# A recommendation model's forward pass on one core: transposes in one run, biases from ScalarE's queue, an early activation and products of zeros

## The chip, the core and the metric

The kernel runs on one core of one Trainium2 chip, in float32. The time is device microseconds of that core. The engines are TensorE (PE in the rows; PEld is its weight loads), VectorE (DVE), ScalarE (ACT), GpSimd (POOL) and SyncE (SP, which here only starts transfers).

## What is computed

512 samples, 13 dense numbers each and one index into each of 26 tables of 12,500 rows of 128 numbers:

```python
x = relu(dense_x @ bot_w0.T + bot_b0)          # 13 -> 512
x = relu(x @ bot_w1.T + bot_b1)                # -> 256
x = relu(x @ bot_w2.T + bot_b2)                # -> 128
ly = vmap(lambda W, idx: W[idx])(emb_W, lS_i)  # 26 rows for each sample
T = concatenate([x[:, None, :], transpose(ly, (1, 0, 2))], axis=1)
Z = einsum('bid,bjd->bij', T, T)               # 27 x 27 pair products
R = concatenate([x, Z[:, _LI, _LJ]], axis=1)   # lower triangle: 351 of them
z = relu(R @ top_w0.T + top_b0)                # 479 -> 1024, "layer 0"
z = relu(z @ top_w1.T + top_b1)                # 1024 -> 1024, "layer 1"
p = sigmoid(z @ top_w2.T + top_b2)             # -> 1
```

## The kernel before

The bottom MLP runs once for all 512 samples, features on partitions: four matmuls of 13 rows (L375), eight of 128 (L381, 16 passes, since a float32 matmul shows as two) and two (L387). ScalarE and VectorE take turns with bias and relu (L222, L290). Behind it 16 blocks of 32 samples follow.

A block m goes through these stages. Every PE stage is written out in program order in the loop at L392, and each engine works through its own list in the order in which it is written.

- **Rows.** POOL gathers 128 embedding rows with each indirect DMA (L215, `rows`); an even block takes 7 (the seventh is shared with the next block), an odd one 6. The whole list of 104 waits only for the indices that VectorE works out at the start, never for a consumer.
- **Row transposes** (L351, `embeddings`), 128x128: four in the first half `(m, 0)`, three (even block) or two (odd block) in the second `(m, 1)`. ScalarE copies the first half to `vecs` (L230), VectorE the second (L321, L323; in an even block also the bottom MLP's output, L326).
- **Pair products** (L404, `zb`), 32 matmuls of 26 columns. ScalarE copies them (L255).
- **Layer 0**: the part of x (L414), two rounds of transposes that bring the products onto partitions (L424, L433, copied by both engines), and the rest (L443). ScalarE applies relu into `h0` (L265).
- **Hidden transposes** (L454, `ht`), two; ScalarE copies them to `h0_t` (L236). There is one such buffer.
- **Layer 1** (L367, `layer1`) in eight chunks of four 256-column matmuls on 32-column tiles. Block m's chunks are spread over block m+1, to fill PE while other engines copy. `HELD` says how many chunks are done at each of six places. VectorE adds the bias and forms the last layer's dot product (L310, L312) of block m-2, behind its row copy of block m.

The last block's layer 1 stands alone at the end (L458), then a tiny matmul (L461), the sigmoid (L269) and the store. The wait for h_t is in `layer1` at its first chunk. The tile of all loads is started by SyncE in one list: indices, `bot_a`, `bot_c`, `bot_b` (the biases), `w0x`, `w0z`, four pieces of `w1`, `rest`.

Of the kernel before, what the change touches and what calls it, by code (L numbers as in the profile page):

```python
# [7 lines left out]
ACT = mybir.ActivationFunctionType  # L8
ALU = mybir.AluOpType

P = 128
B = 512
# [4 lines left out]
Q = 32  # L17
S = P // Q
BLOCKS = B // Q
# [19 lines left out]
HC = H // P  # L39
NJ = H // S  # L40
NI = NJ // P
# [3 lines left out]
KCS = [(i, j) for i in range(NI) for j in range(S)]  # L45
HELD = (0, 2, 3, 5, 6, 7, 8)


def program(nc, idx, bot_first, bot_biases, bot_rest, top_w0x_t, top_w0z_t, top_w1_t, top_rest, emb, out):
    with ExitStack() as ctx:  # L50
        def sb(name, shape, dt=F32):
            return ctx.enter_context(nc.sbuf_tensor(name, shape, dt))
# [4 lines left out]
        def sem(name):  # L57
            return ctx.enter_context(nc.semaphore(name))

        idx_raw = sb("idx_raw", [P, PAIRS * GP], I32)  # L60
        idx_neg = sb("idx_neg", [P, PAIRS * GP], I32)
# [7 lines left out]
        bot_b = sb("bot_b", [P, C0 + C1 + 1])  # L69
# [18 lines left out]
        h0 = sb("h0", [P, NJ])  # L88
        h0_t = sb("h0_t", [P, NI, S, Q])
        h1 = sb("h1", [P, NJ])  # L90
# [43 lines left out]
        probs_done = sem("probs_done")  # L134

        idx_step = sem("idx_step")
        base_scaled = sem("base_scaled")
# [43 lines left out]
        @block.sync  # L181
        def _(sp):
            sp.dma_start(idx_raw[:, :], idx).then_inc(idx_in, 16)
            sp.dma_start(bot_a[:, :], bot_first).then_inc(bot0_in, 16)
            sp.dma_start(bot_c[:, :], bot_rest).then_inc(bot2_in, 16)
            sp.dma_start(bot_b[:, :], bot_biases).then_inc(bot1_in, 16)
            sp.dma_start(w0x[:, :], top_w0x_t).then_inc(w0x_in, 16)
            sp.dma_start(w0z.rearrange("p c n -> p (c n)"), top_w0z_t).then_inc(w0z_in, 16)
            n = HC // W1_DMAS
            for i in range(W1_DMAS):  # L190
                sp.dma_start(w1[:, i * n:(i + 1) * n, :].rearrange("p c n -> p (c n)"), top_w1_t[:, i * n * H:(i + 1) * n * H])\
                    .then_inc(w1_in[i], 16)
            sp.dma_start(rest[:, :], top_rest).then_inc(rest_in, 16)
            sp.wait_ge(probs_done, 1)
            sp.dma_start(out.rearrange("(t p) o -> t (p o)", p=Q), probs[:, :]).then_inc(out_done, 16)
            sp.wait_ge(out_done, 16)
# [23 lines left out]
        def _(act):  # L220
# [11 lines left out]
            def high(m):  # L232
                act.wait_ge(ht_mm, m + 1)
                if m > 0:
                    act.wait_ge(l1_mm, m)
                nc.scalar.activation(h0_t.rearrange("p i j u -> p (i j u)"), ht[:, 0:NI * P], ACT.Copy)\  # L236
                    .then_inc(ht_act, 1)

            act.wait_ge(bot1_in, 16)
            act.wait_ge(bot_mm, 1)  # L240
# [8 lines left out]
            for m in range(BLOCKS):  # L249
                if m > 0:  # L250
                    embeddings(m)
                act.wait_ge(z_mm, m + 1)
# [10 lines left out]
                if m > 0:  # L263
                    act.wait_ge(ht_mm, m)
                nc.scalar.activation(h0[:, :], l0[:, 0:NJ], ACT.Relu).then_inc(h0_act, 1)  # L265
                high(m)
            act.wait_ge(rest_in, 16)
# [4 lines left out]
        @block.vector  # L272
        def _(dve):
            dve.wait_ge(base_set, 2 * S)
            nc.vector.tensor_scalar(idx_base[:, :], idx_base[:, :], ROWS, None, ALU.mult).then_inc(base_scaled, 1)
# [68 lines left out]
        def _(pe):  # L344
# [9 lines left out]
            def layer1(m, first, end):  # L354
                if m < 0:
                    return
                for at in range(first, end):
# [8 lines left out]
                    for n in range(S):  # L366
                        last = nc.tensor.matmul(l1[m % 2][n * Q:(n + 1) * Q, 0:NJ], h0_t[:, i, j, :],  # L367
                                                w1[:, c, n * NJ:(n + 1) * NJ], start=(at == 0), stop=(at == HC - 1))
                if end == HC:
                    last.then_inc(l1_mm, 1)  # L370

            pe.wait_ge(bot0_in, 16)
            for i, b in enumerate((zb, rr, ht, l0)):
                q = slice(i * Q, i * Q + DENSE)
                nc.tensor.matmul(b[:, :], bw0[q, :], dense_sb[q, :], start=True, stop=True).then_inc(bot_mm, 1)  # L375
            pe.wait_ge(bot2_in, 16)
            for i, b in enumerate(l1):
# [12 lines left out]
            last.then_inc(bot_mm, 1)  # L390

            for m in range(BLOCKS):  # L392
                embeddings(m, 1)
                layer1(m - 1, HELD[0], HELD[1])
                pe.wait_ge(em_act, m + 1)
# [10 lines left out]
                last.then_inc(z_mm, 1)  # L406
                layer1(m - 1, HELD[1], HELD[2])

# [18 lines left out]
                last.then_inc(ra_mm, 1)  # L427
                layer1(m - 1, HELD[2], HELD[3])

# [4 lines left out]
                last.then_inc(rb_mm, 1)  # L434
                layer1(m - 1, HELD[3], HELD[4])

# [8 lines left out]
                last.then_inc(l0_mm, 1)  # L445
                layer1(m - 1, HELD[4], HELD[5])
                if m < BLOCKS - 1:
# [7 lines left out]
                last.then_inc(ht_mm, 1)  # L455
                layer1(m - 1, HELD[5], HELD[6])

            layer1(BLOCKS - 1, 0, HC)  # L458
            pe.wait_ge(fold_step, 2)
# [55 lines left out]
```

## Time and profile before

| | us |
|---|---|
| median of 3 runs | 169.09 (167.89 to 170.09) |
| the profiled execution | 167.63 |
| its span | 165.7 |
| PE busy | 148.9 (90%) |
| PE weight loads | 85.7 (52%) |
| POOL busy | 101.0 (61%) |
| ACT busy | 43.7 (26%) |
| DVE busy | 39.0 (24%) |

The span runs from the first to the last instruction in the trace; 1.9 us of the time lie around it. A row of the timeline gives a start, a duration, an engine and a line, and in brackets how long the engine had been idle and what ended that. Matmuls are pipelined, so durations of neighbours overlap and distances between starts say what a group costs. A timeline row such as "x8" merges eight passes, which is four matmuls.

### The profile page before, as it was taken

The numbers are of one execution on the slowest core, as the hardware profiler recorded it, in microseconds if no ns is written. First come the engines' busy times: TensorE is split into PE (matmuls) and PEld (weight loads), VectorE is DVE, ScalarE is ACT, GpSimd is POOL, SyncE is SP. The second block draws the span as 40 slices with busy tenths as digits, with TensorE's granted clock in tenths as the row PEclk, the third lists the DMA queues.
The fourth block names the chain that finished last, engine by engine and source line by source line (L and its number), as shares of the span: only waits on it lengthen the run. The fifth ranks groups of instructions, "written<-read, shape, count | busy, mean of one in ns | idle before, by whom it ended". The sixth has DMA issues, their size and how long they took to land.

```text
span 165.7 us, 6803 instructions
## 1 busy us (share of the span) xinstructions
PE 148.9 (90%) x3078; PEld 85.7 (52%) x3078; DVE 39.0 (24%) x140; ACT 43.7 (26%) x103; POOL 101.0 (61%) x118
## 2 busy tenths in 40 slices
PE   0599958999999999999999999999999999999880
PEld 0144435656565656555556656565656565656340
DVE  2300321213030403132223222221204040404210
ACT  0411323232231403132222232323223141414103
POOL 6777777777777777777777777777777720000000
PEclk9999999999999999999999999999999999999996
DMA  4999993221222122212122212222222210000000
GB/s 132 377 402 381 407 369 72 51 63 51 51 58 60 48 55 66 51 48 65 52 52 58 56 48 64 54 51 56 58 51 53 59 38 4 4 0 6 4 0 1
DMA packets 4973, 14.85 MB, mean 90 GB/s; under 512 B 2129, under 2 KB 2129, under 8 KB 4305
## 3 DMA queue, kind: packets, MB, share of 16 engines
q0 software_dynamic: 3328, 6.82, 16.3%
q1 hardware_dynamic: 1616, 7.60, 12.1%
q8 instruction: 24, 0.39, 1.0%
q14 instruction: 5, 0.03, 0.1%
HBM read 14.41 MB, written 0.00 MB: 87 GB/s over the span
## 4 chain that ended last, share of the span: by engine, by line
PE 86%; ACT 7%; issue 2%; DMA 2%; DVE 1%; ACTq 0%; SPq 0%; DVEq 0%
PE l L367 39%; PE l L443 13%; PE zb L404 7%; PE em L351 6%; PE l L381 6%; PE l L414 4%; ACT h_t L236 4%; PE rr L433 3%; PE rr L424 3%; PE ht L454 2%; DMA bot_a<-in_bot_first 2%; PE zb L375 1%; PE zb L387 1%; ACT L269 1%; ACT L222 1%
## 5 line engine op out<-in xcount | busy, mean ns | idle before, releaser
L215 POOL DMA_INDIRECT rows<-in_emb,idx_all x104 | 98.5, 947 | 31.9 <-issue 31.4
L367 PE MATMUL l<-w,h_t 128*32 128x256 f32 x1024 | 76.9, 384 | 2.8 <-ACT h_t L236 2.2
L367 PEld LDWEIGHTS l<-w,h_t 128*32 128x32 f32 x1024 | 29.8, 109 | 18.3 <-ACT h_t L236 6.8
L443 PE MATMUL l<-w0z,r 126*32 126x256 f32 (+1 forms) x384 | 23.7, 379 | 0.4 <-DVE r L338 0.4
L321 DVE COPY vecs<-em 128x256 f32<-128x256 f32 x16 | 6.8, 426 | 58.0 <-PE em L351 58.0
L351 PE MATMUL em<-ident,rows 128*128 128x128 f32 x104 | 18.2, 288 | 0.0
L351 PEld LDWEIGHTS em<-ident,rows 128*128 128x128 f32 x104 | 11.0, 141 | 13.0 <-issue 13.0
L265 ACT ACTIVATE h<-l 128x256 f32<-128x256 f32 x16 | 6.1, 384 | 41.1 <-PE l L443 41.1
L404 PEld LDWEIGHTS zb<-vecs 128*32 128x32 f32 x1024 | 13.5, 109 | 5.3 <-issue 2.6
L443 PEld LDWEIGHTS l<-w0z,r 126*32 126x32 f32 (+1 forms) x384 | 11.1, 109 | 10.0 <-DVE r L338 3.9
L404 PE MATMUL zb<-vecs 128*32 128x26 f32 x1024 | 14.8, 194 | 1.1 <-issue 0.9
L255 ACT ACTIVATE zs<-zb 128x208 f32<-128x208 f32 x16 | 8.9, 553 | 25.9 <-PE zb L404 25.9
L414 PE MATMUL l<-w0x,x_t 128*32 128x256 f32 x128 | 12.6, 379 | 0.0
L333 DVE COPY feat<-rr 24x124 f32<-24x124 f32 x16 | 4.5, 281 | 32.9 <-PE rr L424 32.9
L236 ACT ACTIVATE h_t<-ht 128x256 f32<-128x256 f32 x16 | 6.1, 384 | 22.5 <-PE l L367 22.0
L381 PE MATMUL l<-bx,bot_c 128*128 128x512 f32 x16 | 9.2, 742 | 2.2 <-ACT bx L222 2.2
L230 ACT ACTIVATE vecs<-em 128x512 f32<-128x512 f32 x16 | 10.1, 629 | 4.0 <-PE em L351 4.0
L424 PEld LDWEIGHTS rr<-ident,zs 128*24 128x24 f32 x288 | 6.0, 102 | 5.8 <-ACT zs L255 5.8
L433 PEld LDWEIGHTS rr<-ident,feat 24*126 24x126 f32 x64 | 5.1, 136 | 7.0 <-ACT feat L261 3.8
L310 DVE TENSOR_TENSOR h<-l,rest 128x256 f32<-128x256 f32 x16 | 6.7, 416 | 6.5 <-PE l L367 6.5
L381 PEld LDWEIGHTS l<-bx,bot_c 128*128 128x128 f32 x16 | 3.8, 242 | 8.4 <-issue 8.4
L424 PE MATMUL rr<-ident,zs 128*24 128x32 f32 (+8 forms) x288 | 7.4, 214 | 0.6 <-ACT zs L255 0.5
(50 smaller groups left out, 78.5 us busy)
## 6 DMA issues: line engine op xcount, KB each, us to landing
w<-in_top_w_t SPq DMA_DIRECT2D x4, 1024.0 KB, 15.5
rows<-in_emb,idx_all POOLq DMA_INDIRECT x104, 3.2
w0z<-in_top_w0z_t SPq DMA_DIRECT2D x1, 1536.0 KB, 10.0
bot_c<-in_bot_rest SPq DMA_DIRECT2D x1, 640.0 KB, 5.2
w0x<-in_top_w0x_t SPq DMA_DIRECT2D x1, 512.0 KB, 5.7
bot_a<-in_bot_first SPq DMA_DIRECT2D x1, 320.0 KB, 3.1
rest<-in_top_rest SPq DMA_DIRECT2D x1, 256.5 KB, 20.4
idx_raw<-in_idx SPq DMA_DIRECT2D x1, 52.0 KB, 1.9
```

Of the source, the lines that this page charges most:

```text
L215: nc.gpsimd.indirect_dma_start(rows[:, c, :], None, emb, bass.IndirectOffsetOnAxis(idx_all[:, c:c + 1], 0))\
L230: nc.scalar.activation(em_dst(m, 0), em_src(0), ACT.Copy).then_inc(em_act, 1)
L236: nc.scalar.activation(h0_t.rearrange("p i j u -> p (i j u)"), ht[:, 0:NI * P], ACT.Copy)\
L255: nc.scalar.activation(zs[:, 1:NF, :].rearrange("p f g -> p g f"), zb[:, 0:GB * TABLES].rearrange("p (g f) -> p g f", f=TABLES), ACT.Copy) ...
L351: last = nc.tensor.transpose(em[h][:, j * P:(j + 1) * P], rows[:, c, :], ident[:, :])
L367: last = nc.tensor.matmul(l1[m % 2][n * Q:(n + 1) * Q, 0:NJ], h0_t[:, i, j, :], w1[:, c, n * NJ:(n + 1) * NJ], start=(at == 0), stop=(at = ...
L381: last = nc.tensor.matmul(b[:, :], bw1[:, c, i * P:(i + 1) * P], bx0[:, c, :], start=(c == 0), stop=(c == C0 - 1))
L404: last = nc.tensor.matmul(zb[s * Q:(s + 1) * Q, g * TABLES:(g + 1) * TABLES], v, v[:, 1:NF], start=True, stop=True)
L414: nc.tensor.matmul(l0[j * Q:(j + 1) * Q, 0:NJ], x_t[:, m * Q:(m + 1) * Q], w0x[:, j * NJ:(j + 1) * NJ], start=True, stop=False)
L424: last = nc.tensor.matmul(ra_out(a)[:, :, INSIDE[k]:INSIDE[k] + COUNT[k]], zs[:, FC * k:FC * (k + 1), :], ident_s[:, :, 0:COUNT[k]], start ...
L433: last = nc.tensor.transpose(rb[0:KZ, s * M:(s + 1) * M], feat[:, s, :], ident[0:M, 0:M])
L443: last = nc.tensor.matmul(l0[j * Q:(j + 1) * Q, 0:NJ], r[0:k, c, :, :], w0z[0:k, c, j * NJ:(j + 1) * NJ], start=False, stop=(c == FC - 1))
```

## The change

- A tile of zeros, `warm`, is set by VectorE first of all. PE multiplies it with itself, two matmuls of 512 columns before the bottom MLP and one behind its first layer; the result is overwritten later. ScalarE applies one relu to a column of it ahead of its first wait for data.
- The biases and `bot_c` are started from ScalarE's queue and not from SyncE's.
- The second half of the row transposes moves from the head of block m+1 to directly behind the hidden transposes of block m. Layer 1 of block m is now done in block m+1 (five chunks, the places are 1, 3, 4, 5) and its last three chunks in block m+2, ahead of the pair products.
- `h0_t` has two buffers. ScalarE copies the first half of the next block's rows between relu and the copy of the hidden transposes, and no longer behind it.

```diff
-HELD = (0, 2, 3, 5, 6, 7, 8)
+AFTER_Z, AFTER_RA, AFTER_RB, AFTER_L0 = 1, 3, 4, 5
...
-        h0_t = sb("h0_t", [P, NI, S, Q])
+        h0_t = [sb(f"h0_t{i}", [P, NI, S, Q]) for i in range(2)]
...
-            sp.dma_start(bot_c[:, :], bot_rest).then_inc(bot2_in, 16)
-            sp.dma_start(bot_b[:, :], bot_biases).then_inc(bot1_in, 16)
...
                 act.wait_ge(ht_mm, m + 1)
-                if m > 0:
-                    act.wait_ge(l1_mm, m)
...
+                if m > 1:
+                    act.wait_ge(l1_mm, m - 1)
...
+            act.dma_start(bot_b[:, :], bot_biases).then_inc(bot1_in, 16)
+            act.dma_start(bot_c[:, :], bot_rest).then_inc(bot2_in, 16)
+            act.wait_ge(warm_set, 1)
+            nc.scalar.activation(first_act[:, :], warm[:, 0:1], ACT.Relu)
...
+            nc.vector.memset(warm[:, :], 0.0).then_inc(warm_set, 1)
...
+            def warm_up(count):
+                for _ in range(count):
+                    nc.tensor.matmul(em[0][:, :], warm[:, 0:P], warm[:, :], start=True, stop=True)
+
+            pe.wait_ge(warm_set, 1)
+            warm_up(2)
             pe.wait_ge(bot0_in, 16)
...
+            warm_up(1)
             pe.wait_ge(bot2_in, 16)
...
+            embeddings(0, 1)
             for m in range(BLOCKS):
-                embeddings(m, 1)
-                layer1(m - 1, HELD[0], HELD[1])
+                layer1(m - 2, AFTER_L0, HC)
...
-                layer1(m - 1, HELD[1], HELD[2])
+                layer1(m - 1, 0, AFTER_Z)
...
-                layer1(m - 1, HELD[5], HELD[6])
-
+                if m < BLOCKS - 1:
+                    embeddings(m + 1, 1)
+
+            layer1(BLOCKS - 2, AFTER_L0, HC)
             layer1(BLOCKS - 1, 0, HC)
```

PE's list around the end of a steady block (an even one, so that an odd one follows), before; `em` are row transposes, `ht` the hidden ones, `l<-w,h_t` layer 1, `l<-w0z,r` layer 0 and `zb` the pair products:

```order
L443 MATMUL l<-w0z,r 32x256 x12
L367 MATMUL l<-w,h_t 32x256 x4
L351 MATMUL em<-ident,rows 128x128 x4
L454 MATMUL ht<-ident,h 128x128 x2
L367 MATMUL l<-w,h_t 32x256 x4
L351 MATMUL em<-ident,rows 128x128 x2
L367 MATMUL l<-w,h_t 32x256 x8
L404 MATMUL zb<-vecs 32x26 x32
L367 MATMUL l<-w,h_t 32x256 x4
```

The same place after:

```order
L456 MATMUL l<-w0z,r 32x256 x12
L373 MATMUL l<-w,h_t 32x256 x4
L357 MATMUL em<-ident,rows 128x128 x4
L467 MATMUL ht<-ident,h 128x128 x2
L357 MATMUL em<-ident,rows 128x128 x2
L373 MATMUL l<-w,h_t 32x256 x12
L417 MATMUL zb<-vecs 32x26 x32
L373 MATMUL l<-w,h_t 32x256 x4
```

The four layer 1 matmuls that parted the transposes stand behind them, with the eight that were there: 12 in one piece.

ScalarE's list over one block, before, from the relu of layer 0 (`h<-l`) on; `h_t` is the copy of the hidden transposes, `vecs` that of the next block's rows:

```order
L265 ACTIVATE h<-l 128x256
L236 ACTIVATE h_t<-ht 128x256
L230 ACTIVATE vecs<-em 128x32x16
L255 ACTIVATE zs<-zb 128x8x26
L260 ACTIVATE feat<-rr 24x4x31
```

And after:

```order
L268 ACTIVATE h<-l 128x256
L231 ACTIVATE vecs<-em 128x32x16
L237 ACTIVATE h_t<-ht 128x256
L258 ACTIVATE zs<-zb 128x8x26
L263 ACTIVATE feat<-rr 24x4x31
```

The two middle copies have changed places. PE's list at the very start is, after:

```order
L380 MATMUL em<-warm 128x512 x2
L387 MATMUL zb<-bot_a 128x512
L387 MATMUL rr<-bot_a 128x512
L387 MATMUL ht<-bot_a 128x512
L387 MATMUL l<-bot_a 128x512
L380 MATMUL em<-warm 128x512
L394 MATMUL l<-bx,bot_c 128x512 x8
```

The two rows of `warm` are new; the rest stood there before.

## Rows read from the trace of the kernel before

**Rows 1.** The page: PE's busy time; its granted clock in 40 slices
```profile
PE 148.9 (90%) x3078; PEld 85.7 (52%) x3078; DVE 39.0 (24%) x140; ACT 43.7 (26%) x103; POOL 101.0 (61%) x118
...
PEclk9999999999999999999999999999999999999996
```

**Rows 2.** Windows of a block: length, busy time by engine, PEclk, DMA share, GB/s
```profile
60.83:69.61 8.78, 8.58 (x195) 5.14 (x191) 2.02 (x7) 2.39 (x7) 6.65 (x8) 1.00 0.24 60
...
139.20:147.40 8.20, 8.11 (x193) 4.87 (x192) 2.32 (x9) 2.35 (x7) 0.00 (x0) 1.00 0.01 2
```

**Rows 3.** Timeline of block ends: start us, us, engine, line, operation [idle before <-releaser]
```profile
53.44 0.55 PE L351 MATMUL em<-ident,rows 128*128 128x128 f32 x3
...
53.92 0.63 ACT L230 ACTIVATE vecs<-em 128x512 f32<-128x512 f32 x1
...
54.56 0.22 DVE L326 COPY vecs<-x_t 128x64 f32<-128x64 f32 x1
...
60.83 0.66 PE L351 MATMUL em<-ident,rows 128*128 128x128 f32 x4
...
61.64 0.64 PE L367 MATMUL l<-w,h_t 128*32 128x256 f32 x8
...
62.21 0.44 PE L351 MATMUL em<-ident,rows 128*128 128x128 f32 x2
...
62.84 1.07 PE L367 MATMUL l<-w,h_t 128*32 128x256 f32 x16 [0.20 <-ACT h_t L236]
...
63.73 0.96 PE L404 MATMUL zb<-vecs 128*32 128x26 f32 x62
```

**Rows 4.** Timeline of the start: ScalarE's table load, the bottom MLP, block 0
```profile
6.45 1.28 ACT L222 ACT_TABLE_LOAD   x1 [6.45 <-PE l L375]
...
8.58 9.24 PE L381 MATMUL l<-bx,bot_c 128*128 128x512 f32 x16 [2.19 <-ACT bx L222]
...
9.56 0.34 PEld L381 LDWEIGHTS l<-bx,bot_c 128*128 128x128 f32 x1 [0.52 <-issue]
...
13.37 0.19 PEld L381 LDWEIGHTS l<-bx,bot_c 128*128 128x128 f32 x1 [0.24 <-issue]
...
17.66 1.02 PE L387 MATMUL zb<-bx,bot_c 128*128 128x512 f32 x2
...
19.81 0.49 PE L351 MATMUL em<-ident,rows 128*128 128x128 f32 x3
...
21.19 0.91 PE L404 MATMUL zb<-vecs 128*32 128x26 f32 x62 [0.89 <-issue]
```

**Rows 5.** The gathers' line: durations and landing of all, then issues 7 and 13
```profile
L215 POOL DMA_INDIRECT rows<-in_emb,idx_all x104: 940/944/1107, 4.0 to 133.0; - x104
...
DMA to landing us min/median/max: 2.5/3.2/6.8
...
rows<-in_emb,idx_all POOLq DMA_INDIRECT x1, 6.2
...
rows<-in_emb,idx_all POOLq DMA_INDIRECT x1, 5.6
```

**Rows 6.** Timeline behind block 0: no layer 1 between the transposes
```profile
26.61 0.66 PE L351 MATMUL em<-ident,rows 128*128 128x128 f32 x4
...
27.18 0.44 PE L454 MATMUL ht<-ident,h 128*128 128x128 f32 x2
...
27.45 0.38 PE L351 MATMUL em<-ident,rows 128*128 128x128 f32 x2
...
27.87 0.42 DVE L321 COPY vecs<-em 128x256 f32<-128x256 f32 x1 [2.84 <-PE em L351]
...
28.98 0.70 PE L404 MATMUL zb<-vecs 128*32 128x26 f32 x60
```

**Rows 7.** Timeline of the end: layer 1 behind the last hidden transposes
```profile
156.10 0.64 PE L367 MATMUL l<-w,h_t 128*32 128x256 f32 x8
...
157.30 3.66 PE L367 MATMUL l<-w,h_t 128*32 128x256 f32 x64 [0.56 <-ACT h_t L236]
```

## Prediction: what the change does to the time

> **What bounds the kernel now.** I read the page's busy shares first: TensorE (PE) works for 90% of the span [rows 1]. The windows then cut the middle into blocks, from the first row transpose of one block to that of the next: 8.78 us, of which PE works 8.58 and GpSimd (POOL) 6.65 [rows 2]. So a block costs what its PE sequence costs, and a gain needs a hole or a switch in that sequence. A late block, when the gathers are over, takes 8.20: POOL's 104 row gathers cost PE about 0.54 us a block while they run [rows 2].
>
> The second stream to watch is those gathers. They follow each other from 4.0 to 133.0 us, so (133.0 - 4.0) / 103 = 1.25 us each [rows 5]. Two blocks take 13 of them (7 for an even one, 6 for an odd one): 16.3 us, against some 17.5 us of PE work.
>
> The start is the third place. PE is at half pace until 12.9 us: a pass of layer 1 of the bottom MLP takes 0.34 + 0.52 = 0.86 us there and 0.19 + 0.24 = 0.43 behind it [rows 4]. That is the pace of 1.2 GHz, then that of 2.4, although the granted clock reads 0.9 or more in all but the last slice [rows 1]; PE was working on the same layer without a pause when the pace changed.
>
> **Steady blocks: one run of transposes.** Before, PE goes: four row transposes, two layer 0 output transposes, one chunk of layer 1 (four matmuls), two or three row transposes, two chunks, pair products. From the first transpose to the products is 63.73 - 60.83 = 2.90 us [rows 3]. The first six transposes and the switch to 32-column matmuls take 61.64 - 60.83 = 0.81, so about 0.122 each and 0.07 for the switch. The lone chunk takes 62.21 - 61.64 = 0.57, though two chunks in a row take 63.73 - 62.84 = 0.89, or 0.43 each and 0.03 once: 0.14 is the switch back to full-width weights. The two row transposes take 62.84 - 62.21 = 0.63 instead of 0.24 + 0.07, since layer 1 then waits for the copy of the transposed hidden block (h_t).
>
> After, it is eight or nine transposes in a row and then three chunks of the previous layer 1: 8 x 0.122 + 0.07 + 3 x 0.43 + 0.03 = 2.38 us for an odd next block, 2.50 for an even one with its ninth. Transposes of the two kinds do follow each other without a gap: behind block 0 the second group of rows starts 27.45 - 27.18 = 0.27 after the hidden ones [rows 6]. The saving is 0.52 or 0.40 us. Blocks 2 to 15 have it: 7 x 0.52 + 7 x 0.40 = **6.44 us**.
>
> Does a new wait eat it? The products need both copies of the row vectors. VectorE's three copies end 54.56 + 0.22 = 54.78, that is 1.34 us after the three transposes that they read began at 53.44 [rows 3]; in the new order these begin 6 x 0.122 = 0.73 after the run's start, so the copies end at 2.07 and the products start at 2.50. ScalarE now copies the row vectors (0.63 us, from about 0.75) before h_t (0.38) [rows 3], ending near 1.76, and h_t is first needed behind the products, where the second buffer also lets it be written while layer 1 still reads the other. Both are covered, with 0.4 us as the smaller margin. VectorE's dot of block m-2 now waits for chunks that end just ahead of the products; it is done some 1.3 us later, long before the next thing PE needs of VectorE.
>
> **Block 1** has no older layer 1, so nothing lies between its transposes and its products. Read from the end of block 0, where the transposes already stand so: the second rows begin 27.45 - 26.61 = 0.84 behind the first, then it is 0.42 until VectorE starts, its copy 0.42 and a handoff 0.06: products 1.74 to 1.80 us after the run's start instead of 28.98 - 26.61 = 2.37 [rows 6]. The two chunks that stood there move behind. Saved: **0.57 us**.
>
> **The end.** Before, hidden transposes to the last layer 1: 157.30 - 156.10 = 1.20 us behind the switch, one chunk and 0.56 of waiting for h_t [rows 7]. After, three chunks (1.29) cover that wait. The two extra chunks are those saved at block 1. Cost: **0.09 us**.
>
> **The start.** The zero tile is written by VectorE near 0.7 to 1.3 us; two cold products of zeros are four passes of 0.86, until about 4.9; the bottom MLP's first layer is then 0.6 us late, and I take it that the clock rises under this longer work ahead of the next layer, as it rose under work before. The early activation moves ScalarE's 1.28 us table load from 6.45 [rows 4] to about 1.7, and the biases on ScalarE's queue no longer stand behind the weights. The first layer then ends near 6.5 and the third product, at full pace, 0.86 later. The eight matmuls of the next layer (16 passes) can start near 7.4 instead of 8.58 and run at 0.43: 14.3 instead of 17.66 [rows 4], so that the second group of rows could be transposed near 16.4 instead of 19.81. But its rows are not there. The seventh gather is issued at 4.0 + 0.16 (what the first one took longer) + 6 x 1.25 = 11.66 and lands 6.2 us later, at 17.9, while the weight loads fill the DMA engines (the thirteenth: 5.6) [rows 5]. No edit issues a gather earlier. So the transposes go from 19.81 to 17.9, and the products, 21.19 - 19.81 = 1.38 behind them [rows 4], to 19.3: **1.91 us**. The three edits at the start are together worth this, with 1.5 us to spare, and I cost the delay of the first matmuls at nothing for that reason.
>
> VectorE's zero fill falls among POOL's index work, ahead of the gathers. The near row: the first gather, issued beside VectorE's fills at 4 us, took 1.107 against the median 0.944 [rows 5]. So 0 to 0.17 us later for every gather; I take 0 (the fill is early and most of the index work follows it). The Trainium skill (SBUF — State Buffer, "Who interferes with whom") says a VectorE instruction with at most one SBUF input outside the two-port modes does not contend with GpSimd. A fill has no input, so by that rule it costs nothing, and the first gather's extra has another cause; by the row the start saves 1.74.
>
> **Given back.** Gathers still end near 134 us while the loop ends earlier. Before, three blocks' products fall behind that time; that of block 13 moves ahead of it and pays the difference of an early and a late block, 8.78 - 8.20 in these two and less by a few hundredths against other early blocks, **0.54 us** [rows 2].
>
> **Sum:** 6.44 + 0.57 - 0.09 + 1.91 - 0.54 = 8.29. The profiled execution was 167.6 us (span 165.7), so 159.3 there; the median of the three runs is 169.09, so I predict **160.8 us**.
>
> **Do the gathers hold the rest?** With products of block 0 at 19.3, block 1's second rows are wanted near 25.5; the thirteenth gather is issued at 11.66 + 6 x 1.25 = 19.2 and lands at 24.8 [rows 5]. Block 3's are wanted two short blocks later, near 41, and land near 4.16 + 25 x 1.25 + 3.2 = 38.6; and from there a new pair of blocks (17.5 - 0.92 = 16.6) is still slower than 16.3. They stay ahead by 0.7 us at the least.
>
> **Rivals.**
> - The start gives nothing: products of zeros don't raise the clock. The third product then takes 1.7 cold us in place of the table load, the second layer starts and ends as late as before, and the 1.91 are gone: 162.7 us. Against it: the change of pace followed busy time. The Trainium skill (TensorE: Matmul & The Clock Gate, "What's actually happening") has activity release the throttle, which fits. 10%.
> - The clock falls again: PE now idles from 16.4 to 17.9 and has little until layer 0. Before, it did little from 20.3 on while the products and layer 0 of block 0 waited for copies, and it kept its pace. Cold for 4 us would cost about 2: 162.8 us. 8%.
> - A new wait for row copies ahead of the products, if these end 0.7 us later than placed above, so 0.3 us behind the point where the products could start: 14 x 0.3 = 4.2 us back, 165.0 us. For it: nine transposes in one run leave VectorE less time than two groups did; against it: its rows in this trace. 7%.
> - Gathers land sooner or the early stages gain more; capped by the 0.7 us above: 159.5, inside my range.
> - Slower: the gathers become the bound. The last one lands at 133.0 + 3.2 = 136.2; its rows are used a late block and a wait ahead of the last layer 1, at 157.30 - 8.20 - 0.56 = 148.5 [rows 2, 5, 7]. A gather would have to take 1.25 + 12.3/104 = 1.37 us before that end moves, by slower index or row traffic once PE's blocks are denser. Each further 0.01 costs 1 us: at 1.41 it is 173 us. Nothing in the trace slows one by more than 0.17 us. 3%.
>
> **Chances.** My forecast 72%. Range 158.8 to 163.5: from full overlap and a further 0.1 us a block, to the first two rivals. What this kernel's runs can tell from no change is about 2%, 165.7 us here: faster 0.93, same 0.05, slower 0.02.
>
> **What would show it.** In the changed profile: first transpose to products 2.4 to 2.5 us; no layer 1 idle ended by h_t; one idle place of the weight loads ahead of row transposes per block and not two; block time about 8.3; the bottom MLP's second layer at 0.43 us a pass from its start; the second rows' transposes near 17.9, ended by a gather; products of block 0 near 19.3. It is wrong if the products wait for VectorE or ScalarE in every block, or if gathers release more than two or three row transposes.

## The result

| us | before | after |
|---|---|---|
| median of 4 runs | 168.49 (166.85 to 170.09) | 159.16 (158.62 to 160.53) |
| the profiled execution | 167.63 | 158.67 |
| its span | 165.7 | 156.7 |

The ratio is 0.9487, 95% interval 0.9431 to 0.9543. The forecast was 160.8 in a range of 158.8 to 163.5. The size of the gain was forecast well, but the experiments below show that the term of the start was worth almost nothing at the end, and that the term for the gathers had the wrong sign.

### The profile page after: what moved, and what is told of

The parts are those of the page before. It is cut to its first block, busy times and chain, and to the rows that moved or that the text cites. A ratio compares the mean times of both kernels' runs of the same rounds, so it can differ in the third digit from the quotient of the medians.

```text
span 156.7 us, 6816 instructions
## 1 busy us (share of the span) xinstructions
PE 145.4 (93%) x3084; PEld 88.1 (56%) x3084; DVE 41.2 (26%) x141; ACT 43.6 (28%) x104; POOL 102.2 (65%) x118
## 4 chain that ended last, share of the span: by engine, by line
PE 77%; POOL 8%; issue 5%; DMA 4%; DVE 2%; ACT 1%; ACTq 0%; DVEq 0%; POOLq 0%
PE l L373 36%; PE l L456 12%; PE em L357 8%; POOL rows L216 7%; PE zb L417 6%; PE l L427 5%; PE rr L437 4%; DMA rows<-in_emb,idx_all 4%; PE rr L446 4%; PE ht L467 2%; DVE feat L340 1%; ACT L274 1%; POOL idx_base L203 1%; DVE h L316 0%; DVE junk L318 0%
## 5 line engine op out<-in xcount | busy, mean ns | idle before, releaser
L216 POOL DMA_INDIRECT rows<-in_emb,idx_all x104 | 99.7, 959 | 31.9 <-issue 31.4
L373 PE MATMUL l<-w,h_t 128*32 128x256 f32 x1024 | 72.6, 383 | 0.1
L373 PEld LDWEIGHTS l<-w,h_t 128*32 128x32 f32 x1024 | 31.1, 109 | 13.9 <-issue 2.8
L357 PE MATMUL em<-ident,rows 128*128 128x128 f32 x104 | 17.5, 282 | 0.6 <-DMA rows<-in_emb,idx_all 0.6
L417 PE MATMUL zb<-vecs 128*32 128x26 f32 x1024 | 13.7, 194 | 1.5 <-issue 1.5
L427 PE MATMUL l<-w0x,x_t 128*32 128x256 f32 x128 | 11.8, 379 | 0.0
L446 PE MATMUL rr<-ident,feat 24*126 24x24 f32 x64 | 6.5, 217 | 1.7 <-DVE feat L340 0.8
L437 PE MATMUL rr<-ident,zs 128*24 128x104 f32 (+8 forms) x288 | 7.4, 215 | 0.2 <-ACT zs L258 0.2
L263 ACT ACTIVATE feat<-rr 24x124 f32<-24x124 f32 x16 | 4.3, 267 | 10.6 <-PE rr L437 10.6
L394 PE MATMUL l<-bx,bot_c 128*128 128x512 f32 x16 | 7.1, 597 | 0.0
## 6 DMA issues: line engine op xcount, KB each, us to landing
w<-in_top_w_t SPq DMA_DIRECT2D x4, 1024.0 KB, 15.6
```

The source lines that it names most:

```text
L216: nc.gpsimd.indirect_dma_start(rows[:, c, :], None, emb, bass.IndirectOffsetOnAxis(idx_all[:, c:c + 1], 0))\
L357: last = nc.tensor.transpose(em[h][:, j * P:(j + 1) * P], rows[:, c, :], ident[:, :])
L394: last = nc.tensor.matmul(b[:, :], bw1[:, c, i * P:(i + 1) * P], bx0[:, c, :], start=(c == 0), stop=(c == C0 - 1))
L417: last = nc.tensor.matmul(zb[s * Q:(s + 1) * Q, g * TABLES:(g + 1) * TABLES], v, v[:, 1:NF], start=True, stop=True)
L427: nc.tensor.matmul(l0[j * Q:(j + 1) * Q, 0:NJ], x_t[:, m * Q:(m + 1) * Q], w0x[:, j * NJ:(j + 1) * NJ], start=True, stop=False)
L437: last = nc.tensor.matmul(ra_out(a)[:, :, INSIDE[k]:INSIDE[k] + COUNT[k]], zs[:, FC * k:FC * (k + 1), :], ident_s[:, :, 0:COUNT[k]], start ...
```

## The profile after

The page's engine line and PE's granted clock, then the groups of layer 1's matmuls and of the row transposes' weight loads (busy, mean ns, idle before and what ended it):

```profile
PE 145.4 (93%) x3084; PEld 88.1 (56%) x3084; DVE 41.2 (26%) x141; ACT 43.6 (28%) x104; POOL 102.2 (65%) x118
...
PEclk9999999999999999999999999999999999999997
...
L373 PE MATMUL l<-w,h_t 128*32 128x256 f32 x1024 | 72.6, 383 | 0.1
...
L357 PEld LDWEIGHTS em<-ident,rows 128*128 128x128 f32 x104 | 11.6, 141 | 8.4 <-issue 6.7
```

The same two groups in the kernel before:

```profile
L367 PE MATMUL l<-w,h_t 128*32 128x256 f32 x1024 | 76.9, 384 | 2.8 <-ACT h_t L236 2.2
...
L351 PEld LDWEIGHTS em<-ident,rows 128*128 128x128 f32 x104 | 11.0, 141 | 13.0 <-issue 13.0
```

Layer 1 no longer waits for h_t: 0.1 us of idle in all, against 2.8. The idle time of the weight loads ahead of row transposes, which the profile puts down to no releaser and the prediction to the switch from 32-column weights, fell from 13.0 us to 6.7. The timeline of a block end, answering to [rows 3]:

```profile
48.55 0.66 PE L357 MATMUL em<-ident,rows 128*128 128x128 f32 x4
49.04 0.38 PE L467 MATMUL ht<-ident,h 128*128 128x128 f32 x2
...
49.26 0.49 PE L357 MATMUL em<-ident,rows 128*128 128x128 f32 x3
49.68 1.50 PE L373 MATMUL l<-w,h_t 128*32 128x256 f32 x24
...
50.33 0.23 DVE L332 COPY vecs<-x_t 128x64 f32<-128x64 f32 x1
51.00 0.77 PE L417 MATMUL zb<-vecs 128*32 128x26 f32 x64
```

From the first transpose to the products are 51.00 - 48.55 = 2.45 us; where the second half has two transposes and not three, they are 2.34. The forecast had 2.50 and 2.38. VectorE's last copy ends at 50.56, 0.4 ahead of the products. The windows of one even and one odd block, answering to [rows 2]:

```profile
48.55:56.77 8.22, 8.08 (x195) 5.05 (x191) 2.46 (x9) 2.35 (x7) 6.33 (x7) 1.00 0.22 59
56.77:64.97 8.20, 8.20 (x194) 5.30 (x190) 2.12 (x7) 2.37 (x7) 6.13 (x7) 1.00 0.21 53
```

And the timeline of the start, answering to [rows 4]:

```profile
1.46 3.67 PE L380 MATMUL em<-warm 128*128 128x512 f32 x4 [1.46 <-DVE warm L279]
...
5.92 0.69 PE L387 MATMUL zb<-bot_a 13*128 13x512 f32 x1 [0.80 <-DMA bot_a<-in_bot_first]
...
7.98 7.11 PE L394 MATMUL l<-bx,bot_c 128*128 128x512 f32 x16
...
17.65 0.55 PE L357 MATMUL em<-ident,rows 128*128 128x128 f32 x3 [0.41 <-DMA rows<-in_emb,idx_all]
...
19.09 0.94 PE L417 MATMUL zb<-vecs 128*32 128x26 f32 x62 [0.89 <-issue]
```

The picture is that of the forecast: the second bottom layer at full pace (7.1 us for 16 passes), the transposes ended by a gather at 17.65, the products at 19.09. It looks like a term met. It is the term that fails below.

By distances in this one profile, the gain of 9.0 us is 2.10 at block 0's products, 0.44 in block 1, 6.61 from there to block 15's products, and -0.15 behind them.

## Experiments

### The start's edits and the blocks' edits apart

`start_only`: the kernel before, with this.

```diff
+            nc.vector.memset(warm[:, :], 0.0).then_inc(warm_set, 1)
...
-            sp.dma_start(bot_c[:, :], bot_rest).then_inc(bot2_in, 16)
-            sp.dma_start(bot_b[:, :], bot_biases).then_inc(bot1_in, 16)
...
+            act.dma_start(bot_b[:, :], bot_biases).then_inc(bot1_in, 16)
+            act.dma_start(bot_c[:, :], bot_rest).then_inc(bot2_in, 16)
+            act.wait_ge(warm_set, 1)
+            nc.scalar.activation(first_act[:, :], warm[:, 0:1], ACT.Relu)
...
+            pe.wait_ge(warm_set, 1)
+            warm_up(2)
             pe.wait_ge(bot0_in, 16)
...
+            warm_up(1)
             pe.wait_ge(bot2_in, 16)
```

> The kernel before with all edits of the start (products of zeros, early activation, biases and bot_c from ScalarE's queue) and none in the blocks. My theory: the first block waits for its seventh gather, so its second row transposes begin near 17.7 us instead of 19.8, the products of block 0 near 19.1, and nothing later changes: 2.1 us off, ratio about 0.9875. Rival (the parts are not additive, the start pays only together with denser blocks): under 1 us off.

Measured: 169.28 us, ratio 1.0103 (1.0026 to 1.0180). About 1% longer, where both theories had it faster. Its four executions took 167.5, 168.7, 169.9 and 170.0. The timeline of the profiled one, and windows with the granted clock in the third column from the right:

```profile
6.40 1.22 PE L387 MATMUL zb<-bot_a 13*128 13x512 f32 x1 [1.17 <-DMA bot_a<-in_bot_first]
...
8.42 2.08 PE L380 MATMUL em<-warm 128*128 128x512 f32 x2
...
22.01 0.71 PE L417 MATMUL zb<-vecs 128*32 128x26 f32 x62 [0.90 <-issue]
```

```profile
25.00:27.00 2.00, 1.56 (x25) 0.81 (x24) 0.26 (x1) 0.00 (x0) 1.39 (x3) 0.89 0.15 37
27.00:30.00 3.00, 2.95 (x20) 1.97 (x20) 0.43 (x1) 1.29 (x3) 2.39 (x3) 0.51 0.31 67
30.00:32.00 2.00, 2.00 (x92) 1.38 (x84) 0.00 (x0) 0.55 (x1) 1.39 (x3) 1.00 0.17 43
```

Three things. `bot_a` comes at 6.40 and not at 4.3. The first products of zeros did not change PE's pace here: the third one still takes 2.08 us, and the passes of the second bottom layer fall to 0.43 only behind 13 us. And the granted clock falls to 0.51, the 1.2 GHz level, from about 26.6 to 30 us, behind the stretch in which block 0 leaves PE waiting for copies: a rival of the prediction, in an execution of another kernel.

`blocks_only`: the changed kernel without those lines.

> The changed kernel without the edits of the start; order of the blocks, two h_t buffers and ScalarE's order stay. My theory: what is left of the 9.3 us beyond the start's 2.1, so 7.2 us off, ratio about 0.957, with 2.35 and 2.45 us from first transpose to products. Rival (the early start is what keeps the blocks dense): under 6.4 us off, or products of early blocks waiting.

Measured: 159.65 us, ratio 0.9537 (0.9490 to 0.9585), which overlaps that of the whole change: 7.9 us off beside its own executions of the kernel before, where 7.2 was expected. The products of block 0 and of block 15, in `blocks_only` and then in the changed kernel:

```profile
21.15 0.94 PE L411 MATMUL zb<-vecs 128*32 128x26 f32 x62 [0.89 <-issue]
...
141.27 0.76 PE L411 MATMUL zb<-vecs 128*32 128x26 f32 x64
```

```profile
141.11 0.77 PE L417 MATMUL zb<-vecs 128*32 128x26 f32 x64
```

A lead of 2.06 us at block 0 (19.09 against 21.15) has shrunk to 0.16 at block 15. No row of either trace waits for a gather behind block 1. Something else draws the two together: in steady state a block takes 8.12 us in `blocks_only` and 8.21 in the changed kernel.

### The two halves of the start

`clock_only` has the zero tile and the three products and none of ScalarE's edits; `act_queue_only` has these and the zero tile that the early activation reads, and no products.

> The kernel before with only the zero tile and its three products on TensorE. My theory (either half of the start's edits would do, since the seventh gather caps the gain): the second bottom layer starts near 8.9 us, at 0.43 us a pass, ends near 16, and the second row transposes wait for the gather at 17.7: 1.9 to 2.1 us off. Rival (zeros do nothing to the clock and only the earlier first activation pays): 0 to 0.5 us slower, passes of 0.86 us until about 12.9.

> The kernel before with the early activation and ScalarE's queue for biases and bot_c, no products of zeros. My theory: the second bottom layer starts near 7.2 instead of 8.6 us but at 0.86 us a pass. If the pace rises after as much work as before, it ends 1.4 us earlier and that is the gain. Rival (the pace rises at the same moment, 12.9 us, however early the layer starts): 1.6 more passes are done by then, and the gain is 0.7 us.

Measured: `clock_only` 166.86 us, ratio 0.9976 (0.9950 to 1.0002); `act_queue_only` 167.51, ratio 1.0041 (1.0012 to 1.0069). The theories had 0.7 to 2.1 us off. The rival of `clock_only`, 0 to 0.5 us slower, is nearer in time but not in its passes of 0.86 us until 12.9. In the profiled execution of `clock_only` the pace rose near 11 us, products of block 0 began at 20.59, and the clock was then at its lower level from 24.5 to 27.9. In `act_queue_only` the second bottom layer began at 9.50 and not at 7.2, since `bot_a` came at 6.50. The products of block 0 and block 4 in the kernel before stand at 21.19 and 54.96. In the two kernels:

```profile
20.59 0.78 PE L415 MATMUL zb<-vecs 128*32 128x26 f32 x62 [0.89 <-issue]
...
54.97 0.93 PE L415 MATMUL zb<-vecs 128*32 128x26 f32 x62
```

```profile
54.97 0.94 PE L410 MATMUL zb<-vecs 128*32 128x26 f32 x62
```

Both are back at 54.97 by block 4. Both had been late, not early, by block 1: its products, at 28.98 in the kernel before, begin at 29.44 in `clock_only`, whose lead of 0.60 the slow clock had eaten, and at 29.13 in `act_queue_only`. So what is seen here is a delay that disappears. `start_only` is at 56.22 in block 4, 1.26 later: one gather.

Neither a rise of the pace near 11 us nor the fall of the clock can be put down to the products of zeros. In the seven profiled executions without them the pace rises between 11.3 and 13.8 us; in the seven with them between 10.8 and 13.6 in six, and near 5, where PE had worked on nothing else, only in the first profile of the changed kernel. The fall shows in eight of the fourteen, each time behind the products of block 0, and in three of these (`before_few_gathers`, `shift_half`, `shift_full`, all below) PE's start is that of the kernel before. The page's row of `shift_half`:

```profile
PEclk9999995999999999999999999999999999999998
```

With the fall, from block 0's products to block 1's are 8.5 to 9.7 us in the kernels with the old order of blocks, and 7.79 in the kernel before.
 Seven gathers take 7 x 1.25 = 8.75 us, and 8.75 is what a block of the kernel before takes (54.96, 63.73, 72.50, 81.22, 89.96). So the loop may be pinned to the gathers. Products and gathers in the kernel before, at block 4 and at block 13, when the gathers are over:

```profile
54.96 0.95 PE L404 MATMUL zb<-vecs 128*32 128x26 f32 x62
...
55.43 0.94 POOL L215 DMA_INDIRECT rows<-in_emb,idx_all  x1 [0.30 <-issue]
...
55.75 0.19 PE L404 MATMUL zb<-vecs 128*32 128x26 f32 x1
...
56.28 0.56 ACT L255 ACTIVATE zs<-zb 128x208 f32<-128x208 f32 x1 [1.73 <-PE zb L404]
```

```profile
133.80 0.71 PE L404 MATMUL zb<-vecs 128*32 128x26 f32 x62
...
134.35 0.19 PE L404 MATMUL zb<-vecs 128*32 128x26 f32 x1
...
134.58 0.56 ACT L255 ACTIVATE zs<-zb 128x208 f32<-128x208 f32 x1 [1.20 <-PE zb L404]
```

ScalarE starts on the products 1.32 us after they begin with a gather issued 0.47 us into them, and 0.78 without one. That is two pauses and not one: the last product starts 0.79 us after the first and not 0.55, and ScalarE 0.53 us behind it and not 0.23. From blocks 4 to 12 a gather always begins 0.40 to 0.48 us into the products, and the distance to the next stage (L424) is 1.90 to 1.94 us instead of 1.40. Where a gather begins 0.85 us in, as in even blocks after the change, it is 1.67, and 1.48 in that kernel without gathers. There the products take the 0.77 us that they take without one (51.00 and 141.11 above), and only ScalarE is late, 1.06 us after them and not 0.81:

```profile
52.06 0.55 ACT L258 ACTIVATE zs<-zb 128x208 f32<-128x208 f32 x1 [1.93 <-PE zb L417]
```

### Without most gathers

`before_few_gathers` and `after_few_gathers`: gathers for blocks 0 to 3 only, whose rows all later blocks read again. What is left out is 78 gathers and their traffic.

```diff
-            for m in range(BLOCKS):
+            for m in range(4):
                 for h in range(2):
                     for c in cols_of(m, h):
...
-                cols = cols_of(m, h)
-                pe.wait_ge(row_in[2 * m + h], 16 * len(cols))
+                cols = cols_of(m % 4, h)
+                if m < 4:
+                    pe.wait_ge(row_in[2 * m + h], 16 * len(cols))
```

> The kernel before with gathers for blocks 0 to 3 only; later blocks read those rows again (78 gathers and their transfers left out). New theory (the pair products pay up to 0.53 us whenever a gather is issued just before or in them, and the loop is pinned to the gathers' grid of 1.25 us): every block from 5 on takes 8.2 instead of 8.75 us, products to the next stage 1.40, so 9 to 10 blocks by 0.54 are gone: 5 us off, about 162. Rival (block time is TensorE's own and the last three blocks are shorter for another reason): no change before block 13, 167.5.

> The changed kernel with gathers for blocks 0 to 3 only. New theory: blocks from 5 on take what the rows of the prediction give without gathers, 8.20 less 0.50 or so, 7.75 us, products to the next stage 1.4 to 1.48; some 10 blocks by 0.45 are gone, about 154.5. Against the kernel before with as few gathers the difference is then 14 x 0.47 plus about 1 us. Rival (the changed kernel's blocks don't feel the gathers): 159.

Measured: 161.93 us, ratio 0.9653 (0.9600 to 0.9707), and 156.18 us, ratio 0.9237 (0.9140 to 0.9333), where 162 and 154.5 were expected. Windows of single blocks, of the first and then of the second:

```profile
59.34:67.56 8.22, 8.03 (x195) 4.81 (x191) 2.02 (x7) 2.38 (x7) 0.00 (x0) 1.00 0.01 3
100.46:108.69 8.23, 8.14 (x195) 4.90 (x192) 2.32 (x9) 2.39 (x7) 0.00 (x0) 1.00 0.01 2
```

```profile
58.68:66.44 7.76, 7.76 (x195) 5.07 (x191) 2.12 (x7) 2.37 (x7) 0.00 (x0) 1.00 0.02 3
66.44:74.30 7.86, 7.86 (x196) 5.16 (x192) 2.45 (x9) 2.37 (x7) 0.00 (x0) 1.00 0.02 4
```

Without gathers a block takes 8.23 before and 7.81 after. The order of transposes saves 0.42 us a block, where 0.46 was forecast: 0.55 and 0.45 up to the products, less 0.08, since the next stage follows them after 1.48 instead of 1.40. With gathers the blocks take 8.75 and 8.21: the gathers cost the kernel before 0.52 a block and the changed one 0.40. That `after_few_gathers` is above 154.5 is its start: in the profiled execution, its longest, its block 0 products are at 21.20 and block 1's, behind a fall of the clock, at 29.69, against 19.09 and 26.44. Without gathers no such delay is made good: its four executions run from 153.8 to 156.8.

### The stream of gathers moved

`shift_half` and `shift_full` put three and six fills ahead of POOL's first gather.

```diff
             gp.wait_ge(idx_step, 3)
+            for i in range(3):
+                nc.gpsimd.memset(pad[:, i, :], 0.0)
```

> The kernel before with three small fills on GpSimd ahead of the first gather, so that the whole stream of gathers comes some 0.6 us later (half a gather). Block 1 wants its rows over 2 us after they land, so no row is waited for. Theory of the pinned loop: blocks 4 to 12 sit at the same distance from a gather as before, so products of block 4 move by about +0.6 us (or -0.65) and the end with them: 168.1 or 166.9. Rival (gathers that land in time don't matter): products of block 4 within 0.1 us of 54.96, time unchanged.

> The same with six fills, some 1.25 us, about one whole gather. Theory of the pinned loop: the grid is where it was, with one gather fewer at any time, so products of block 4 stay near 54.96 and the time at 167.5, while half the delay moved it. Rival (delay of the gathers costs by its length): twice the change of the half shift. Rival (it doesn't matter): both unchanged.

The fills were shorter than planned: first gather at 4.46 (+0.44) and 4.89 (+0.87). First gather and products of block 4 in the two:

```profile
4.46 1.11 POOL L218 DMA_INDIRECT rows<-in_emb,idx_all  x1 [0.17 <-issue]
...
55.40 0.97 PE L407 MATMUL zb<-vecs 128*32 128x26 f32 x62
```

```profile
4.89 1.11 POOL L218 DMA_INDIRECT rows<-in_emb,idx_all  x1 [0.17 <-issue]
...
57.11 0.95 PE L407 MATMUL zb<-vecs 128*32 128x26 f32 x64
```

The products move by exactly 0.44 us, and by 2.15 = 0.87 + 1.25 + 0.03, and again a gather begins 0.48 and 0.61 us into them. The block 0 products of `shift_half` had been earlier than in the kernel before (20.39), and its block 1 products, behind the fall of the clock, 0.42 later. So it isn't a delay handed on: in all six kernels with the old order of blocks and all gathers, a gather begins 0.39 to 0.61 us into the products of block 4, wherever block 0 had been, and blocks take about 8.75 us from there. The medians show little of it (ratios 1.0004 and 1.0009, both within 0.5% of 1), perhaps as different executions of one kernel settle on different places of the grid. The two profiles of the changed kernel do (in even blocks 0.85 us into the products in one, 0.6 in the other); of the kernels here there is one each. Those of `shift_half` lie at 167.2 to 167.3 and 167.9 to 168.0, those of the kernel before beside them mostly at 166.8 and 167.5 to 167.7. `shift_full` was meant to be a whole gather and was 0.70 of one; with that shift the grid itself moves, and the loop went with it to the next place, so what a whole gather does was not tested.

### The changed kernel again, and variants

`after_again` is the changed kernel, on the same chip as the three that follow.

> The changed kernel once more, beside the next three. From its first measurement: 159.2 us, ratio 0.949. A theory of a loop pinned to the gathers' grid also expects its executions to lie in steps, and the pace of the bottom MLP to differ between executions.

159.19 us, ratio 0.9496 (0.9445 to 0.9547). This profiled execution has the late start, third product of zeros and products of block 0:

```profile
8.39 2.08 PE L380 MATMUL em<-warm 128*128 128x512 f32 x2
...
22.02 0.71 PE L417 MATMUL zb<-vecs 128*32 128x26 f32 x62 [0.90 <-issue]
```

Its products of block 0 come 2.9 us later than in the other profiled execution, even later than in the kernel before; its span is 157.2 against 156.7. That is the clearest sign that a lead at block 0 does not reach the end.

`c_on_sync` moves one line back.

```diff
-            act.dma_start(bot_c[:, :], bot_rest).then_inc(bot2_in, 16)
...
+            sp.dma_start(bot_c[:, :], bot_rest).then_inc(bot2_in, 16)
             sp.dma_start(w0x[:, :], top_w0x_t).then_inc(w0x_in, 16)
```

> The changed kernel with the large bot_c transfer back on SyncE's queue behind bot_a; the biases stay on ScalarE's. Theory (the second queue makes bot_c share the engines with bot_a and lands bot_a 1.5 to 2 us late; the loop then wipes out most of what the start gains): bot_a lands near 4.1 and not 5.9, products of block 0 at most 1 us earlier, end within 0.5 us of the changed kernel. Rival (start gains pass through to the end): 1 us or more faster than the changed kernel.

159.47 us, ratio 0.9492 (0.9453 to 0.9531), the same as the changed kernel. `bot_a` took 3.7 us from issue to landing, against 5.1 in `after_again`; PE started on it at 5.17, and on the products of block 0 at 20.44, 1.6 us ahead of `after_again` and 1.35 behind the other profile of the changed kernel.

`one_run` takes the kernel before, a second h_t buffer and this.

```diff
+            embeddings(0, 1)
             for m in range(BLOCKS):
-                embeddings(m, 1)
+                layer1(m - 2, HELD[5], HELD[6])
                 layer1(m - 1, HELD[0], HELD[1])
...
                 last.then_inc(ht_mm, 1)
-                layer1(m - 1, HELD[5], HELD[6])
+                if m < BLOCKS - 1:
+                    embeddings(m + 1, 1)
+
+            layer1(BLOCKS - 2, HELD[5], HELD[6])
```

> The kernel before with two h_t buffers and all transposes in one run, but only one chunk of layer 1 left for the block after next, ScalarE's order and the start unchanged. Theory (the gain is the lost switch and the h_t wait, not the three held chunks): 2.35 and 2.45 us from first transpose to products as in the changed kernel, time within 0.5 us of it, about 159.5. Rival (h_t needs the three chunks as cover): a wait of 0.1 to 0.2 us at layer 1's first chunk, 1.5 to 3 us slower than the changed kernel.

159.10 us, ratio 0.9492 (0.9448 to 0.9536). Its block end:

```profile
59.01 0.66 PE L351 MATMUL em<-ident,rows 128*128 128x128 f32 x4
59.51 0.38 PE L455 MATMUL ht<-ident,h 128*128 128x128 f32 x2
59.72 0.38 PE L351 MATMUL em<-ident,rows 128*128 128x128 f32 x2
60.03 1.50 PE L367 MATMUL l<-w,h_t 128*32 128x256 f32 x24
61.35 0.84 PE L405 MATMUL zb<-vecs 128*32 128x26 f32 x51
```

2.34 us again, with no wait for h_t. PE waits for h_t once in this trace, 0.26 us in block 1, which keeps its 2.36 us from first transpose to products. The one run of transposes and the second buffer, with one chunk held over, carry the whole gain; three held chunks, ScalarE's new order and the start add nothing that these runs can tell. How much of it is the lost switch and how much the lost wait was not tested apart.

`split_products` moves one of three chunks into the middle of the products.

```diff
-                layer1(m - 2, AFTER_L0, HC)
+                layer1(m - 2, AFTER_L0, HC - 1)
...
                 for g in range(GB):
+                    if g == GB // 2:
+                        layer1(m - 2, HC - 1, HC)
                     for s in range(S):
```

> The changed kernel with one of the three layer 1 chunks ahead of the pair products moved between their two halves. Theory (a gather's issue holds back only TensorE's short-matmul stretch, and long matmuls hide it): each half is half as long, the gathers' cost falls from about 0.41 to 0.2 us a block or less, 2 to 3 us faster than the changed kernel, near 156.5. Rival (a pause of 0.3 us near each gather stops whatever runs, or two more switches cost as much): same time or slower.

159.89 us, ratio 0.9531 (0.9491 to 0.9571): not faster. With the chunk inside, products to the next stage take 1.89 us without gathers and 1.89 to 2.10 with them, so at this place the gathers' cost did fall, from 0.31 (the mean of 0.43 and 0.19) to about 0.13 us. But in three blocks PE stood idle for 0.4 to 0.8 us behind the next stage, as here:

```profile
59.02 0.63 PE L373 MATMUL l<-w,h_t 128*32 128x256 f32 x5 [0.55 <-issue]
```

Nothing in the trace says what PE waits for there. The profiled execution took 163.16 us where five of the seven took 159.4 to 160.6, so these pauses may be its own, and they don't explain the median. The theory of the short-matmul stretch is half supported, as half of a gather's cost lies behind the last product, and its remedy failed. No version tried is clearly faster than the changed kernel.

There was less to win than the 0.40 us a block suggests. A pair of blocks consumes 13 gathers, and in steady state it takes just as long as 13 gathers do: 16.25 us in `blocks_only`, 16.26 in `one_run`, 16.42 in the changed kernel, some of whose gathers are longer (see the end). Without gathers the pair takes 15.6. The last gather of the changed kernel begins at 134.01 and lands 4.0 us later, at 138.0, and its rows are transposed from here:

```profile
139.48 0.38 PE L357 MATMUL em<-ident,rows 128*128 128x128 f32 x2
```

So, as an estimate from these two numbers, about 1.5 us could be saved ahead of that point before rows are waited for. In the kernel before these rows lie ready for more than 11 us.

More of the change, by code:

```diff
@@ L58, in sem @@
             return ctx.enter_context(nc.semaphore(name))
+        warm = sb("warm", [P, B])
+        first_act = sb("first_act", [P, 1])
         idx_raw = sb("idx_raw", [P, PAIRS * GP], I32)
@@ L134, in program @@
         probs_done = sem("probs_done")
+        warm_set = sem("warm_set")
         idx_step = sem("idx_step")
@@ L233, in high @@
                 act.wait_ge(ht_mm, m + 1)
-                if m > 0:
-                    act.wait_ge(l1_mm, m)
-                nc.scalar.activation(h0_t.rearrange("p i j u -> p (i j u)"), ht[:, 0:NI * P], ACT.Copy)\
+                if m > 1:
+                    act.wait_ge(l1_mm, m - 1)
+                nc.scalar.activation(h0_t[m % 2].rearrange("p i j u -> p (i j u)"), ht[:, 0:NI * P], ACT.Copy)\
                     .then_inc(ht_act, 1)
+            act.dma_start(bot_b[:, :], bot_biases).then_inc(bot1_in, 16)
+            act.dma_start(bot_c[:, :], bot_rest).then_inc(bot2_in, 16)
+            act.wait_ge(warm_set, 1)
+            nc.scalar.activation(first_act[:, :], warm[:, 0:1], ACT.Relu)
             act.wait_ge(bot1_in, 16)
@@ L249, in _ @@
             for m in range(BLOCKS):
-                if m > 0:
-                    embeddings(m)
                 act.wait_ge(z_mm, m + 1)
@@ L265, in _ @@
                 nc.scalar.activation(h0[:, :], l0[:, 0:NJ], ACT.Relu).then_inc(h0_act, 1)
+                if m < BLOCKS - 1:
+                    embeddings(m + 1)
                 high(m)
@@ L366, in layer1 @@
                     for n in range(S):
-                        last = nc.tensor.matmul(l1[m % 2][n * Q:(n + 1) * Q, 0:NJ], h0_t[:, i, j, :],
+                        last = nc.tensor.matmul(l1[m % 2][n * Q:(n + 1) * Q, 0:NJ], h0_t[m % 2][:, i, j, :],
                                                 w1[:, c, n * NJ:(n + 1) * NJ], start=(at == 0), stop=(at == HC - 1))
@@ L427, in _ @@
                 last.then_inc(ra_mm, 1)
-                layer1(m - 1, HELD[2], HELD[3])
+                layer1(m - 1, AFTER_Z, AFTER_RA)
                 pe.wait_ge(ra_act, m + 1)
@@ L434, in _ @@
                 last.then_inc(rb_mm, 1)
-                layer1(m - 1, HELD[3], HELD[4])
+                layer1(m - 1, AFTER_RA, AFTER_RB)
                 if m == 0:
@@ L445, in _ @@
                 last.then_inc(l0_mm, 1)
-                layer1(m - 1, HELD[4], HELD[5])
+                layer1(m - 1, AFTER_RB, AFTER_L0)
                 if m < BLOCKS - 1:
```

## The prediction, point by point

- **Steady blocks, 6.44 us.** Right in mechanism, and near in size: 0.42 us a block without gathers against 0.46, or 5.9 in all. The waits that were checked (row copies, h_t) stayed covered by the 0.4 us forecast.
- **Block 1, 0.57, and the end, 0.09.** 0.55 in `blocks_only`; 0.44 in the changed kernel, where the second rows waited 0.2 us for the thirteenth gather, which the prediction had landing 0.7 us ahead. The end cost 0.15.
- **The start, 1.91.** This step failed. The sum took a lead at block 0 to be a lead at the end, "2.1 us" in one profile and nothing at the end. Two of its parts were wrong too. I costed the queue edit at nothing for having 1.5 us to spare, but `bot_c` beside `bot_a` lands `bot_a` 1.6 to 2.2 us later (5.92 to 6.50 against 4.29), which used up the spare time in every execution where the pace rose late. And products of zeros do not reliably raise the pace before the bottom MLP: near 5 us in one profile, near 11 in that of `clock_only`, near 13 in those of `start_only` and `after_again`, and between 11.3 and 13.8 in kernels without them.
- **Given back, 0.54.** This step failed too, and with the wrong sign. It took the gathers' cost as fixed, 0.54 us for each block beside them. The cost depends on where a gather's issue falls: 0.53 us at 0.40 to 0.48 us into the pair products of the kernel before, 0.43 at 0.40 and 0.19 at 0.85 in the changed one, nothing where one begins 0.3 before and the next 0.9 or more behind. The kernel before pays in every block, because seven gathers (8.75) are just longer than its own block (8.23) and the gather's pause supplies the 0.52 between them. From block 1's to block 15's products, beyond 8.23 or 7.81 us a block, gathers cost 6.1 us before, 5.4 in the changed kernel and 3.6 in `blocks_only`: 0.7 or 2.5 us of gain where the sum had a loss.
- **VectorE's fill.** 0 was taken, 0.17 was the bound. The first gather began at 4.02 and took 1.11 us in both kernels, the second began at 5.43 and 5.44. So it cost nothing, and the rule cited agrees with the trace. In `shift_full` the first gather begins at 4.89, when VectorE's fills are over, and takes 1.11 as well, so what made the first one longer was no fill.
- **The sum.** In `blocks_only`, which has no edit of the start, from block 1's products to block 15's are 141.27 - 28.39 = 112.88 us, against 121.28 in the kernel before: 8.40 off, where the sum had 6.44 - 0.54 = 5.90. PE's own time gives 5.9 and the cheaper gathers 2.5, and these make good the 1.91 that did not reach the end. That the total came within 1.1 us of the measured gain of 9.3 is therefore luck in part. So is the 160.8: it counts down from a median of three, 169.09, and later executions of the kernel before have medians of 167.5 to 167.7; from there the same 8.29 gives 159.3.
- **The rivals.** "The start gives nothing", at 10%, came true in its effect, by other causes than zeros that do nothing, and not at its price of 162.7, since it was priced with blocks as cheap as forecast. The clock's second fall, at 8%, shows in eight of the fourteen profiles and in neither of the changed kernel, and its delay is made good by block 4 in `clock_only`, but not in `start_only`, which goes on one gather later. The new wait for row copies did not come, nor did rows land too late. The slower rival's figures don't fit each other: from 1.37 us a gather, 0.04 more at 1 us for each 0.01 adds 4 us and not the 12 up to 173. Nothing else rests on them; gathers began every 1.26 us.
- **The gathers hold the rest.** They did not release any row behind block 1, as forecast. They still set the block time, not by their landing but by the moment of their issue: seven to a block before, 13 to a pair of blocks after.

## To carry to other kernels

If a loop's period equals a small multiple of another engine's period, look at the distance between the two in each iteration before you trust a lead at the start: a loop that settles on such a grid can swallow a lead or a delay, and the block's own time shows only when that stream is taken away. Test a gain at the start by the same landmark at the end. Put matmuls of one tile shape together; a lone group between transposes cost 0.14 us here on top of its own time, and another 0.2 for a copy that it should have covered.

## What the runs showed of the hardware

- **Gathers and the handover of short products.** From the start of 32 matmuls of 26 columns to ScalarE's copy of them it takes up to 0.54 us longer when GpSimd begins an indirect DMA within them: 0.24 in the products and 0.30 behind the last one. In the kernel before, no weight load begins from 125.34 to 125.55 us, around the gather that begins at 125.44, and they are dense on either side; at 133.8, with no gather, they are dense throughout. What is shared in that moment stays open.
- **Gathers that take longer.** In the changed kernel some gathers take 1.11 us and not 0.94, one in each pair of blocks:

```profile
51.71 0.43 DVE L318 SCALAR_TENSOR_TENSOR junk<-h,rest 128x256 f32<-128x256 f32 x1
...
51.85 1.11 POOL L216 DMA_INDIRECT rows<-in_emb,idx_all  x1 [0.30 <-issue]
```

Each begins 0.12 to 0.14 us into VectorE's dot product, whose two inputs are both in SBUF. The gather's length goes by this distance: 1.15 us at 0.09 (`after_again`, 45.48), 1.11 at 0.14, 0.99 at 0.25, and 0.94 or 0.95 from 0.32 on or where the gather begins first. The addition ahead of the dot product has one input in PSUM and delays none: the gather at 59.51, 0.14 us into it, takes 0.95. The changed kernel's mean gather is 959 ns against 947 before, and 13 gathers then take the 16.42 us of its pair of blocks, which is how it is pinned too. By the Trainium skill (SBUF — State Buffer, "Who interferes with whom") a VectorE instruction with two SBUF inputs contends with a GpSimd instruction that reads SBUF, as the gather does for its indices. The trace agrees, with 0.17 us, for a gather that begins in the first 0.3 us of the dot product, and shows no delay of one that begins ahead of it.
- **The clock at the start.** The granted clock reads 1.00 while passes take 0.86 us, so the bottom MLP's pace has to be read from the distance of weight loads. It reads 0.51 where the clock fell later, and there both agree: four row transposes take 0.9 us against 0.5. Two executions of the changed kernel rose to the full pace at 4.9 and at 13.0 us.
- **Two queues, one landing later.** The 3.5 KB of biases landed 2.1 us after their issue from ScalarE's queue, against 4.9 behind `bot_c`. The price was `bot_a`, 5.2 us in `start_only` against 3.1.
